# Edge messages of a graph layer: one of three direction terms moved from a scaled one-hot matmul to a fused VectorE operation

### What is the reference?

```python
w1, w2, w3, w4 = jnp.split(w, 4, axis=-1)             # per edge, 128 wide each
x0e, x1e = split_irreps(x[edge_src])                  # 128 and 128 x 3
sh0, sh1 = edge_sh[:, 0], edge_sh[:, 1:4]             # sh1: three directions
out0 = w1 * x0e * sh0 + w4 * (einsum('eum,em->eu', x1e, sh1) / sqrt(3))
out1 = w2[:, :, None] * x0e[:, :, None] * sh1[:, None, :] + w3[:, :, None] * x1e * sh0
edge_feat = merge_irreps(out0, out1)
out = segment_sum(edge_feat, edge_dst)
```

### What was edited?

The scaled one-hots `ohs` hold two directions instead of three, and the wide matmul has 256 columns instead of 384. The term of the third direction is made by VectorE: a fused operation for each tile multiplies the common part of the messages by the edge's third direction value and adds it to the third direction part of the messages. It waits for the instruction that ended the messages before, and `msg_ready` comes after it. The load of an edge's small values now also waits for `msg_ready`, since VectorE reads them late. Some semaphores on which nobody waits are merged into one.

```diff
-        ohs = sb("ohs", [P, 2, 2, SH - 1, P], scope=sweep2)
+        ohs = sb("ohs", [P, 2, 2, SH - 2, P], scope=sweep2)
...
                         sp.wait_ge(dot_mul, g - (U - 1))
+                        sp.wait_ge(msg_ready, g - (U - 1))
                     sp.dma_start(ed[:, c, :, :], sd2[:, bass.ds(g * 2, 2), D:ROW]).then_inc(ed2[c], 16)
...
-                        mm = pe.matmul(psA[:, P:D], mm_sb[:, u, k, D:D + P], ohs[:, u, k, :, :].rearrange("p m n -> p (m n)"),
+                        mm = pe.matmul(psA[:, P:3 * P], mm_sb[:, u, k, D:D + P], ohs[:, u, k, :, :].rearrange("p m n -> p (m n)"),
                                        start=False, stop=(alone or k == 1))
...
-                        if which[-1] == (1, 3):
+                        if which[-1] == (1, 2):
                             ins.then_inc(oh_sh_ready, 1)
...
-                          (3, scaled_rows((0, 1), (0, 2), (0, 3), (1, 1), (1, 2), (1, 3))), ring=U)
+                          (3, scaled_rows((0, 1), (0, 2), (1, 1), (1, 2))), ring=U)
...
-                    v.wait_ge(t_done, g + 1)
-                    v.tensor_tensor(mm_sb[:, u, :, 0:P], wS[:, :, 1, 1, :], mm_sb[:, u, :, 0:P], ALU.add).then_inc(msg_ready, 1)
+                    v.wait_ge(t_done, g * 2 + 1)
+                    v.tensor_tensor(mm_sb[:, u, :, 0:P], wS[:, :, 1, 1, :], mm_sb[:, u, :, 0:P], ALU.add).then_inc(t_done, 1)
+                    v.wait_ge(t_done, g * 2 + 2)
+                    for k in range(2):
+                        ins = v.scalar_tensor_tensor(mm_sb[:, u, k, 3 * P:D], mm_sb[:, u, k, D:D + P], ed[:, c, k, DIR + 2:DIR + 3],
+                                                     mm_sb[:, u, k, 3 * P:D], ALU.mult, ALU.add)
+                    ins.then_inc(msg_ready, 1)
...
-        issue2 = sem("issue2")
...
-                        gp.sem_inc(issue2, 1)
+                        gp.sem_inc(issue, 1)
```

More of the change, by code:

```diff
@@ L233, in build @@
         fa_ready = sem("fa_ready")
-        issue_a = sem("issue_a")
         xs_turned = sem("xs_turned")
@@ L500, in hidden_in @@
                     after(act, att_turned, b)
-                    act.sem_inc(issue_a, 1)
+                    act.sem_inc(issue, 1)
                     act.activation(att.rearrange("p (c n) -> p c n", n=EA), er[:, b * NS:b * NS + NS, 0:EA], ACT.Copy).then_inc(att_ready, 1)
@@ L731, in build @@
         acc_done = sem("acc_done")
-        issue1 = sem("issue1")
         ft_turned = sem("ft_turned")
@@ L800, in gather @@
                         gp.wait_ge(row_done, g - (U - 1))
-                        gp.sem_inc(issue1, 1)
+                        gp.sem_inc(issue, 1)
                     gp.wait_ge(ed_in[c], n * 16)
-                    gp.sem_inc(issue1, 1)
+                    gp.sem_inc(issue, 1)
                     for k in range(2):
@@ L925, in build @@
         stats_ready = sem("stats_ready")
-        issue3 = sem("issue3")
         mv_ready = sem("mv_ready")
@@ L981, in residual @@
                     v.wait_ge(hb_ready, q + 1)
-                    v.sem_inc(issue3, 1)
+                    v.sem_inc(issue, 1)
                     for k in range(2):
@@ L1234, in load_factors @@
                         sp.wait_ge(w_done, g - (R - 1))
-                        sp.sem_inc(issue2, 1)
+                        sp.sem_inc(issue, 1)
                     sp.dma_start(ef[:, c % R, :, :], sd2[:, bass.ds(g * 2, 2), 0:D]).then_inc(ef_in[c % R], 16)
```

### What did one profiled run look like?

How to read it: one execution, slowest core, us unless ns; L and a number is a source line. 1 busy time by engine, 2 the same in 40 slices (tenths; PEclk the granted TensorE clock), 3 DMA queues, 4 the chain that set the end, 5 groups by cost and what they waited for, 6 DMA issues and landing times. The chain is left out here.

```text
span 1111.0 us, 23076 instructions
## 1 busy us (share of the span) xinstructions
PE 935.7 (84%) x5515; PEld 606.1 (55%) x5516; DVE 840.2 (76%) x2094; ACT 626.7 (56%) x1929; POOL 720.6 (65%) x859
## 2 busy tenths in 40 slices
PE   4676788609999999678389999999999999999963
PEld 1133333205555554368367777777777777777643
DVE  7875654307877777687179999999999999999857
ACT  2343534302333333256278888888888888888720
POOL 5777777757777777110267777777777777777600
PEclk9676888959999999889689999999999999999986
DMA  9645566647777777301588888888888888888402
GB/s 342 254 189 201 221 241 240 237 140 214 213 213 213 213 213 209 68 33 68 194 266 267 254 268 262 263 265 252 265 257 270 255 266 261 258 264 257 160 1 95
DMA packets 130320, 239.33 MB, mean 215 GB/s; under 512 B 58068, under 2 KB 70906, under 8 KB 130140
## 3 DMA queue, kind: packets, MB, share of 16 engines
q0 software_dynamic: 39840, 164.07, 45.0%
q1 hardware_dynamic: 90044, 74.39, 21.9%
q10 hardware_dynamic: 384, 0.28, 0.1%
HBM read 184.55 MB, written 54.12 MB: 215 GB/s over the span
## 5 line engine op out<-in xcount | busy, mean ns | idle before, releaser
L1250 POOL DMA_INDIRECT ring<-tab_d,ed x166 | 165.4, 996 | 68.8 <-DMA ed<-slots_d 25.5
L888 PE MATMUL ps<-ring,aw 128*128 128x512 f32 x332 | 187.6, 653 | 20.6 <-DVE aw L836 13.3
L805 POOL DMA_INDIRECT ring<-xt_d,ed x166 | 158.4, 954 | 59.6 <-issue 40.8
L1299 PE MATMUL ps<-oh,mm_sb 128*128 128x128 f32 x1328 | 186.2, 284 | 6.9 <-DVE acc L1437 6.9
L483 POOL DMA_INDIRECT slots_d<-stage,stage_pos x157 | 156.5, 997 | 47.8 <-issue 46.3
L1299 PEld LDWEIGHTS ps<-oh,mm_sb 128*128 128x128 f32 x1328 | 167.9, 193 | 24.3 <-issue 16.2
L1364 ACT ACTIVATE dot<-ring,ed 128x128 f32<-128x128 f32 x498 | 153.7, 387 | 0.1
L1353 ACT ACTIVATE ohs<-oh,ed 128x128 f32<-128x128 f32 x498 | 153.4, 386 | 0.5 <-PE ps L1301 0.5
L1301 PE MATMUL ps<-ohs,mm_sb 128*128 128x384 f32 x332 | 136.3, 492 | 0.0
L596 PE MATMUL ps<-wf,x 32*128 32x512 f32 x320 | 72.6, 830 | 48.5 <-ACT stage L525 33.2
L889 PEld LDWEIGHTS ps<-ring,aw 128*128 128x128 f32 x332 | 64.8, 195 | 82.6 <-issue 82.6
(11 more groups left out here) (234 smaller groups left out, 1762.0 us busy)
## 6 DMA issues: line engine op xcount, KB each, us to landing
ef<-slots_d SPq DMA_DIRECT2D x83, 512.0 KB
ilb<-f_d SPq DMA_DIRECT2D x83, 128.0 KB, 5.3
tab_d<-tabrow SPq DMA_DIRECT2D x5, 896.0 KB, 3.6
ed<-slots_d SPq DMA_DIRECT2D x166, 8.0 KB, 3.4
ring<-xt_d,ed POOLq DMA_INDIRECT x166, 3.8
ring<-tab_d,ed POOLq DMA_INDIRECT x166, 5.3
xt_d<-x SPq DMA_DIRECT2D x10, 257.0 KB, 3.4
out<-outrow SPq DMA_DIRECT2D x5, 512.0 KB, 2.8
```

The costliest lines, as they stand in the source:

```text
L805: gp.indirect_dma_start(xg[:, c, k, :], None, xt_d[:, :], bass.IndirectOffsetOnAxis(ap=ed[:, c, k, JD:JD + 1].bitcast(I32), axis=0))\
L888: pe.matmul(ps[:, 2 * u, :], aw[:, r, k, :], xg[:, c, k, 0:D], start=(alone or k == 0), stop=(alone or k == 1))
L1250: gp.indirect_dma_start(xj[:, r, k, :], None, tab_d[:, :], bass.IndirectOffsetOnAxis(ap=ed[:, c, k, JD:JD + 1].bitcast(I32), axis=0))\
L1299: pe.matmul(psA[:, P * m:P * m + P], mm_sb[:, u, k, P * m:P * m + P], oh[:, c % R, k, :], start=((alone or k == 0) and m == 0), stop=False)
```

### How fast was the old version?

| | |
|---|---|
| median of 3 runs | 1107.12 us (1106.97 to 1114.35) |
| profiled execution | 1112.95 us, span 1111.0 us |
| granted TensorE clock over the span | 0.915 |
| busy over the span: PE, PEld, DVE, ACT, POOL | 84%, 55%, 76%, 56%, 65% |
| busy in 800 to 900 us, in the second sweep: PE, PEld, DVE, ACT, POOL | 99.89, 72.86, 91.73, 85.50, 76.82 us |
| granted clock and DMA share in 800 to 900 us | 1.00, 0.84 |

### What happened to the run time?

Run time went up by 7.5%.

The changed kernel takes 1192.28 us (median of 4 runs, 1188.52 to 1197.83) against 1108.74 us: 1.0746 times the time before, 95% interval 1.0697 to 1.0795, so 83.5 us slower. The stages ahead of the second sweep have kept their times: in the profiled executions GpSimd's first dot addition of the sweep starts at 559.1 us before and 559.6 after, its last at 1057.7 and 1138.6. So 80.4 of the 85.1 us by which the span has grown lie between these two.

The account below looks back on a forecast made before the run. VectorE was to become the limit in the second sweep: 4.35 us plus 1.3 to 1.39 plus 0.55 added makes 6.2 to 6.3 us a turn, about 0.23 more; over 80 turns 18 us, so 1125 us, range 1109 to 1138.

Parts of the forecast that it names:

- the direction: Whole kernel: slower by over 1% had chance 0.70, within 1% 0.25, faster by over 1% 0.05.
- VectorE becomes the limit, and its wait for ScalarE's logarithm is used up: Second sweep: VectorE's added work uses up its wait ahead of the softplus, 0.31 us a turn, and VectorE sets the pace.
- The wait of the fused operations for the instruction that ends the messages costs about 0.1 us: VectorE, second sweep: that instruction takes 0.41 us, while the next started 0.33 us after it; waiting adds about 0.1 us.
- The two fused operations take 0.45 to 0.54 us of VectorE's turn: VectorE, second sweep: two 128x128 operations, the nearest such starting every 0.27 us; at most 0.54 us a turn, 0.45 likely.
- From softplus to the weights product VectorE needs 1.3 to 1.39 us: VectorE's turn: this stretch can't be quicker than the factor matmuls between; 1.39 us before, perhaps 1.3 after.
- Only one of the two shortened matmuls lies on the chain through TensorE, which could run in 5.8 us: Softplus, factor matmuls, other matmuls, logarithm: one of two savings of about 0.25 us a tile counts, giving about 5.8 us.
- The sum, 0.23 us a turn: Second sweep's turn: 0.55 us added on VectorE, wait for the logarithm used up; 6.2 to 6.3 us, about 0.23 us more.

### Why was the prediction wrong: the direction held, the price of the fused operations didn't?

The forecast was 1125 us (1109 to 1138), slower; the measured time is 1192.28 us against 1108.74 before. The main cause of the loss is that each of the two new fused VectorE operations a turn, with two tensor inputs in SBUF, is held until one of GpSimd's two dot additions has ended. These run at the same moment and take 0.73 us each, and so the fused operations took 832 ns on average instead of about 350. With one input of the fused operations moved to PSUM, at the price of one more VectorE instruction, the kernel took 1124.55 us; with one of the two additions left out, 1155.67 us; with the fused operations left out, 1076.15 us.

- **VectorE becomes the limit, and its wait for ScalarE's logarithm is used up.** Right. VectorE went from 91.73 to 98.40 us busy in 100, and that wait from 22.7 us in 440 to 2.1 in 460. It was also gone in the kernel with one input in PSUM, where nothing was held.
- **The wait of the fused operations for the instruction that ends the messages costs about 0.1 us.** Right: the next instruction starts 0.45 us after that one, 0.33 before.
- **The two fused operations take 0.45 to 0.54 us of VectorE's turn.** This step failed. The pair took 1.59 us from its start to the next instruction in the turn shown, 832 ns an instruction on average. The price was taken from a fused operation of the first sweep, which starts every 0.27 us, and what GpSimd does at the moment at which the new ones would run was left out. In the first sweep, too, both tensor inputs lay in SBUF, but GpSimd was at a gather there (351.42 to 352.37 us, beside the operation at 352.01), and not at an addition. The trace of the kernel before held the collision: in the turn at 801 us the last instruction of the messages ran from 801.35, so that the new operations would start at about 801.80, and GpSimd's additions ran from 801.82 and from 802.63. With one input in PSUM the pair took 0.52 us beside the same additions: the price was right for an operation that meets no addition.

```profile
801.35 0.42 DVE L1430 TENSOR_TENSOR mm_sb<-ps,mm_sb 128x256 f32<-128x256 f32 x1
...
801.82 0.73 POOL L1258 TENSOR_TENSOR dot<-dot 128x256 f32<-128x256 f32 x1 [0.81 <-ACT dot L1364]
...
802.63 0.72 POOL L1260 TENSOR_TENSOR dot<-dot 128x256 f32<-128x256 f32 x1
```

- **From softplus to the weights product VectorE needs 1.3 to 1.39 us.** Too long: 1.18 us in the changed kernel (803.09 to 804.27). Before, TensorE began the factors 0.25 us after the softplus had ended, since it was at the second wide matmul; after, 0.06 us.
- **Only one of the two shortened matmuls lies on the chain through TensorE, which could run in 5.8 us.** Too little, it seems for the same reason. With the fused operations left out the turn was 5.7 us, and the kernel took 0.9702 times the time before (0.9661 to 0.9742). None of that reached the measured kernel: with the fused operations added and nothing narrowed it took 1192.74 us, the same as the change.
- **The sum, 0.23 us a turn.** Measured: 7.08 instead of 6.03 us, 1.05 more. With one input in PSUM the turn was 6.16 us, though VectorE has one instruction more there, which takes 0.07 us. So without the hold the turn of the change would be about 6.09 us, 0.06 over the kernel before, and the hold makes 0.99 of the 1.05 us (1.59 - 0.52 = 1.07 in the turn shown). For the time, 83 turns of 0.07 us are 6 us, and 1124.55 - 6 = 1119 us is an estimate for the change without the hold, about 1% slower than the 1110.02 us beside it. That kernel was not run.

The direction came out as forecast, but mostly for another reason: by this estimate what the forecast counted makes about 9 of the 83.5 us, and the rest comes from the hold, for which the forecast had no term.

The Trainium skill, "SBUF — State Buffer", section "SBUF: two separate sides", states such a rule: VectorE and GpSimd share one pair of SBUF ports as "an **exclusive lock**, not a bandwidth split", and a VectorE operation with two SBUF inputs contends for it with a GpSimd operation that reads SBUF, the second to start being held until the first is done. On VectorE's side the traces agree: the fused operation ended 0.15 us after the addition that it met (808.66 after 808.51, 809.46 after 809.31), took about 350 ns where the addition started 0.2 us or more later, and wasn't held with one input in PSUM, 345 ns beside the same addition. Who starts first can't be read from recorded starts this close: the second fused operation of that turn is recorded at 808.58, 0.01 us ahead of the addition at 808.59, and was held all the same, as others up to 0.02 us ahead were. On GpSimd's side the turn in which VectorE came first shows no hold: the addition at 815.11 started while the fused operation ran (814.88 to 815.23) and took 0.72 us as elsewhere. The runs tell the reads apart by where the tensors lie; which port it is, none of them can show.

Why the two meet in nearly every turn is also in the trace. The additions wait for ScalarE's dot products; these follow, in ScalarE's fixed order, a step that waits for TensorE (804.98), and TensorE's factor matmuls before it waited for VectorE's softplus (803.42). The fused pair follows the same softplus by VectorE's own order. Both paths took 4.7 us here (softplus at 803.09, addition at 807.78, pair at 807.79). A pair that came first by 0.23 us had a cheaper turn, 1.10 us.

### What carries over to other kernels?

Before VectorE is given an operation with two tensor inputs in SBUF, look up in the timeline what GpSimd does at that moment, and add the remaining duration of an operation like the additions here to the price; the same instruction in another stage gives only the price that it has without such a neighbour. If they must meet, keep one input in PSUM: here that took an instruction from about 870 to 345 ns beside a busy GpSimd, and the kernel from 1192.28 to 1124.55 us, even with one more instruction. Before the time from one engine's end to another's start is taken as fixed, look whether the second engine was still at its own last instruction: TensorE began 0.25 us after the softplus had ended while it was at the wide matmul, and 0.05 to 0.06 us after it once that was shorter.

### What did the runs show of the hardware that was not expected?

An instruction with a single SBUF tensor input seems to be held too. With the fused operations left out, VectorE's comparison of 128x256 that writes `ohT` met GpSimd's second addition. Timeline and line views (min/median/max ns) of that kernel:

```profile
801.60 0.73 POOL L1257 TENSOR_TENSOR dot<-dot 128x256 f32<-128x256 f32 x1
...
801.89 0.58 DVE L1455 TENSOR_SCALAR ohT<-ilb,pcol 128x256 fp32r<-128x256 f32 x1
```

```profile
L1455 DVE TENSOR_SCALAR ohT<-ilb,pcol x63: 344/581/797, 643.0 to 995.7; 128x256 fp32r<-128x256 f32 x63
```

In the changed kernel it runs after the additions in this stretch, and is never slower than 346 ns:

```profile
L1460 DVE TENSOR_SCALAR ohT<-ilb,pcol x51: 334/337/346, 639.7 to 994.7; 128x256 fp32r<-128x256 f32 x51
```

In the turn shown it ended at 802.47, 0.14 us after the addition's end at 802.33, nearly the same distance as for the fused operations. Elsewhere in the sweep of the changed kernel five of these comparisons did start beside the second addition: they took 567 to 590 ns and ended 0.15 us after it. The kernel before had it as well, at a median of 371 and at most 587 ns. A product of the same 256 elements with an input in PSUM takes 0.42 us and was not held beside GpSimd's one-hots (806.16 us in the kernel before, with the one-hots from 805.85 to 807.06). So the comparison is quicker alone and can be dearer in company. That the addition holds it is read from these times only; no run took the addition away and left the rest as it was.
